# Taking up the second chunk's first two batches one iteration later, a reciprocal root moved into the strings, and row numbers read before the wait

## The chip, the cores and the metric

The kernel runs on one core of a Trainium2 chip. The metric is device time in microseconds (us), the median of several executions; lower is better. In the text PE is TensorE, DVE is VectorE, ACT is ScalarE, POOL is GpSimd and SP is SyncE.

## The reference

A small language model tower on 8 sequences of 512 tokens. Cut to what matters:

```python
params = quantum_params[token_ids]            # 36 angles per token
ev = _circuit_expvals(params)                 # 6 expectation values per token
h = ev @ post_w.T + post_b                    # 192 wide
q, k, v = split(layernorm(h) @ W_qkv + b_qkv)
h = h + softmax(q @ k.T / sqrt(192)) @ v      # per sequence
x = layernorm(h)
p, e = top_k(x @ Wg, 2)                       # 2 of 8 experts per token
h = h + sum(softmax(p) * (gelu(x @ W1[e] + b1[e]) @ W2[e] + b2[e]))
```

## The kernel before

Five instruction streams are written out by hand, one per engine, and meet only at semaphores; each engine does its stream strictly in order. A token is 32 numbers wide (six expectation values and constants), because everything 192 wide is a product with a small matrix. A batch is one sequence, four tiles of 128 tokens.

First come the circuits, in two chunks of four batches (batches 0 to 3, and 4 to 7). The second chunk's circuit is worked off in pieces beside the first chunk's attention: a part on DVE, and the strings on POOL (`pair_strings(1)`). When both are there, DVE forms the expectation values (`both_ends(1)`) and the variances (`variance1(1)`), POOL raises them to the power -1/2 (`rstd1`), and DVE scales them (`features(2)` for batch 4, `features(3)` for batches 5 to 7). Only then can batch 4 begin.

The attention is a loop over i, in which each batch passes through several iterations. For a batch b:

- iteration b-2: PE `factor(b)`, `keys(b)`; ACT copies them out; PE the first half of the scores for the maxima, DVE `row_max(b, 0)`.
- iteration b-1: the second half, `row_max(b, 1)`, `spread_max(b)`.
- iteration b: PE `queries(b)`, and the transposed scores in two halves, each followed by a `softmax` half on ACT.
- iteration b+1: PE `context(b)`, `merged(b)`; DVE `context(b)`; PE `a_transpose(b)`, `gram(b)`.
- iteration b+2: DVE `variance2(b)`, `route(b)` (the top two experts), `slots(b)`, `normed(b)`, `shares(b)`; PE `ranks(b)`; ACT `gap_exponent(b)`.
- iterations b+3 and b+4: `a2_transpose(b)`, and `residual(b, 0)` and `residual(b, 1)`.

`both_scores(bt, bs, h)` issues a half of the transposed scores of batch bt and a half of the plain scores of batch bs together, if both batches exist. In the program's lists these are the lines with `bank_b<-queries_t,keys_t` and with `bank_a<-keys_t,wt`. A batch number of 8 (BATCHES) stands for no batch.

POOL's stream beside that loop is: `rstd2(0)`, `scatter(0, 0)`, the two `rstd1` of the second chunk, then for each b `rstd2(b+1)`, `scatter(b, 1)`, `scatter(b+1, 0)` and so on. `scatter(b, k)` writes the rows of batch b, ordered by expert, in four indirect transfers; it waits for `slots(b)` and `shares(b)` (semaphore `gates_done`). `rstd2(b)` is a power over 128x4 numbers that waits for `variance2(b)`, and `normed(b)` on DVE waits for it.

Iteration 2 is special in the kernel before (`late`): batch 4 is not there yet, so its `factor`, `keys` and first scores are put at the iteration's end, behind `gram(1)`. `queries(3)` behind them waits for the copied keys of batch 4, since both use `bank_d`.

At the end come the experts: DVE makes a table of where each of 71 blocks of 128 rows begins (`table_done`), SP and ACT load the first block group when all scatters have landed (`scattered`), PE, ACT and DVE work on a block, and POOL adds the 128 results to the output in one indirect transfer per block.

Of the kernel before, what the change touches and what calls it, by code (L numbers as in the profile page):

```python
# [30 lines left out]
def build(nc, token_ids, angles, emb_two, emb_raw, qkv_w, gate_w, up_w, down_w, out):  # L31

    P = 128
# [6 lines left out]
    T = TOKENS // P  # L40
# [5 lines left out]
    STEP = 4  # L46
# [9 lines left out]
    CT = max(COUNT)  # L56
    LATE = [LAST[c] - 2 for c in range(CHUNKS - 1)]
    ANGLE_TILES = (16, 11, 5)
    ANGLE_LAST = [sum(ANGLE_TILES[:p + 1]) for p in range(len(ANGLE_TILES))]
# [19 lines left out]
    with ctx:  # L79
# [297 lines left out]
        def _(sp):  # L377
# [22 lines left out]

            def load_block(m):
                row = sp.value_load(t_i[0:1, 0, m:m + 1], min_val=0, max_val=ROWS - P)
# [6 lines left out]
            for m in range(RING * STEP):  # L409
                if m >= STEP or m % 2 == 0:  # L410
                    load_block(m)
            for m in range(BLOCKS):
                sp.wait_ge(added[m % RESULTS], 16 * (m // RESULTS) + 16)
                sp.sem_inc(landed, 1)
                if m + RING * STEP < BLOCKS:
                    load_block(m + RING * STEP)
            sp.wait_ge(h2_out, 16 * BATCHES)

        @block.gpsimd
        def _(pool):  # L420
# [33 lines left out]
            def pjoin():  # L454
                pool.wait_ge(pair_step, psteps[0])
# [51 lines left out]

            def pair_strings(c):

# [168 lines left out]
        def _(dve):  # L678
# [509 lines left out]
            for i in range(-2, BATCHES + 2):  # L1188
                late = i in LATE
# [19 lines left out]
                if i == 2:  # L1209
                    normed(0)  # L1210
                if i >= 2:
                    slots(i - 2)
                if i == 2:
                    shares(0)
                if i + 2 < BATCHES and not late:
# [12 lines left out]
                if i > 2:  # L1228
                    normed(i - 2)
                    shares(i - 2)  # L1230
# [88 lines left out]
        def _(act):  # L1319
# [76 lines left out]
            for i in range(-2, BATCHES + 4):  # L1396
                late = i in LATE
                if 0 <= i < BATCHES:
# [3 lines left out]
                if 4 <= i:  # L1402
                    h2_copy(i - 4, 0)
                if -2 < i < BATCHES - 2 and not late:
                    spread_u(i + 2)
                if 0 <= i + 1 < BATCHES:
                    spread_w(i + 1)
# [4 lines left out]
                if 4 <= i:  # L1412
                    h2_copy(i - 4, 1)
                if i + 2 < BATCHES and not late:
                    wt_copy(i + 2)
                    keys_copy(i + 2)
# [8 lines left out]
                if 2 < i < BATCHES + 2:  # L1425
                    gap_exponent(i - 2)
                if 3 <= i < BATCHES + 3:
                    a2t_copy(i - 3)
                if late:
                    wt_copy(i + 2)  # L1430
                    spread_u(i + 2)
                    keys_copy(i + 2)

# [15 lines left out]
            def up_now_copy(s):  # L1449
# [3 lines left out]
                act.copy(up_now[:, s % 2, :], bank_c[:, 0:HID]).then_inc(up_now_copied, 1)  # L1453

            up_now_copy(0)
            up_now_copy(1)
            act.wait_ge(scattered, 16 * 2 * T)
            act.wait_ge(table_done, 1)
            for m in range(1, STEP, 2):
                row = act.value_load(t_i[0:1, 0, m:m + 1], min_val=0, max_val=ROWS - P)  # L1460
                act.dma_start(xb[:, 0, m, :], routed[bass.ds(row, P), :]).then_inc(block_in[0], 16)
            xt_copy(0)
# [9 lines left out]
        def _(pe):  # L1472
# [40 lines left out]
            def keys(b):  # L1513
                pe.wait_ge(u_spread, b + 1)
                if b == 1:
                    pe.wait_ge(keys_copied, 1)
                if b >= 2:
                    pe.wait_ge(queries_copied, b - 1)
                for j in range(TILES):
# [12 lines left out]
            def queries(b):  # L1532
                pe.wait_ge(w_spread, b + 1)
                pe.wait_ge(w_rep_done, b + 1)
                pe.wait_ge(keys_copied, min(b + 2, BATCHES))
                for j in range(TILES):
# [97 lines left out]
            for i in range(-2, BATCHES + 4):  # L1634
                late = i in LATE
                if 0 <= i < BATCHES:
# [10 lines left out]
                if i + 2 < BATCHES and not late:  # L1647
# [11 lines left out]
                if late:  # L1659
# [111 lines left out]
```

## Time and profile before

| | us |
|---|---|
| median of 3 runs | 358.01 (357.54 to 358.68) |
| profiled execution, its own time | 358.93 |
| profiled execution, span of instructions | 357.2 |
| POOL busy in it | 255.8 (72%) |
| PE busy in it | 229.7 (64%) |
| DVE busy in it | 171.4 (48%) |
| ACT busy in it | 94.5 (26%) |

### The profile page before, as it was taken

The page shows a single profiled execution, that of the slowest core. Times are in us where ns is not written, and L with a number is a line of the kernel's source. Part 1 is how long each engine was busy: PE and PEld are TensorE (multiplying, and loading weights), DVE is VectorE, ACT ScalarE, POOL GpSimd, SP SyncE. Part 2 cuts the span into 40 slices and gives each one's busy share as a digit, 9 for nine tenths or more (in the row PEclk, how much of TensorE's full clock was granted, in tenths as well). Part 3 has the DMA queues.
Part 4 walks back from the last instruction along what each step waited for, and adds up shares of the span by engine and source line. Part 5 has one row for each costly group of instructions (what it writes and reads, how often), then busy time and mean ns, then how long its engine had stood idle before and what let it go on. Part 6 is the DMA issues. An engine that isn't in the chain of part 4 may idle for free. (4 is left out here: it accounts for less than half of the span.)

```text
span 357.2 us, 6148 instructions
## 1 busy us (share of the span) xinstructions
PE 229.7 (64%) x1590; PEld 155.6 (44%) x1590; DVE 171.4 (48%) x636; ACT 94.5 (26%) x223; POOL 255.8 (72%) x288
## 2 busy tenths in 40 slices
PE   0823964877126876747225379999999659989600
PEld 0613532243103443433112147777777438767500
DVE  5758997488975586654332922232322112222200
ACT  1002003255111565432014022332433122333100
POOL 5778978159958078788777508888885688888854
PEclk9999995559655899855555589999999979999955
DMA  7610049500000011101112115665554266555520
GB/s 202 171 16 6 0 175 382 231 3 0 2 6 7 6 53 59 59 31 36 55 57 80 33 17 60 68 65 62 63 57 51 29 65 64 61 65 58 57 20 0
DMA packets 28141, 22.61 MB, mean 63 GB/s; under 512 B 15434, under 2 KB 25546, under 8 KB 27787
## 3 DMA queue, kind: packets, MB, share of 16 engines
q0 software_dynamic: 13296, 7.95, 19.9%
q1 hardware_dynamic: 14524, 14.23, 12.3%
q8 instruction: 15, 0.25, 0.3%
q14 instruction: 18, 0.15, 0.1%
q10 hardware_dynamic: 288, 0.03, 0.1%
HBM read 7.25 MB, written 15.63 MB: 64 GB/s over the span
## 5 line engine op out<-in xcount | busy, mean ns | idle before, releaser
L671 POOL DMA_INDIRECT out<-up x71 | 110.0, 1550 | 40.4 <-DVE up L1310 15.5
L1700 PE MATMUL bank_b<-down,up 128*128 x426 | 87.5, 342 | 5.2 <-issue 2.3
L622 POOL DMA_INDIRECT routed<-rows,slot x64 | 62.7, 980 | 30.2 <-issue 18.1
L1700 PEld LDWEIGHTS bank_b<-down,up 128*128 128x128 f32 x426 | 69.5, 192 | 22.7 <-issue 18.8
L1310 DVE TENSOR_SCALAR up<-bank_b,up 128x192 f32<-128x192 f32 x71 | 29.7, 418 | 98.0 <-PE bank_b L1700 83.8
L440 POOL DMA_INDIRECT theta_all<-angles,ids x32 | 31.9, 996 | 10.8 <-issue 9.0
L1441 ACT ACTIVATE up<-bank_a 128x384 f32<-128x384 f32 x71 | 31.3, 497 | 2.6 <-PE bank_a L1690 2.2
L1630 PE MATMUL bank_a<-m,a2t 32*128 32x192 f32 x64 | 13.7, 510 | 24.0 <-issue 14.7
L1557 PE MATMUL bank_b<-queries_t,keys_t 32*128 32x512 f32 x64 | 23.9, 822 | 6.8 <-DVE nmax L1096 3.9
L1564 PE MATMUL bank_a<-keys_t,wt 32*128 32x512 f32 x64 | 25.2, 870 | 4.1 <-DVE nmax L1096 2.1
L1453 ACT COPY up<-bank_c 128x384 f32<-128x384 f32 x18 | 8.6, 478 | 62.9 <-PE bank_c L1679 62.9
L1096 DVE TENSOR_REDUCE nmax<-bank_a 128x2 f32<-128x1024 f32 x16 | 19.5, 1219 | 11.1 <-PE bank_a L1564 11.1
L1679 PE MATMUL bank_c<-up_all,up 128*128 128x384 f32 x36 | 16.3, 536 | 9.4 <-DVE up L1270 8.7
L1358 ACT ACTIVATE prob<-bank_b 128x1024 f32<-128x1024 f32 x16 | 16.4, 1024 | 16.1 <-PE bank_b L1557 16.1
L1630 PEld LDWEIGHTS bank_a<-m,a2t 32*128 32x128 f32 x64 | 7.2, 260 | 30.7 <-issue 23.5
L1690 PE MATMUL bank_a<-up 32*128 32x128 f32 x426 | 17.8, 295 | 0.5 <-ACT up L1447 0.4
L1690 PEld LDWEIGHTS bank_a<-up 32*128 32x128 f32 x426 | 14.5, 193 | 5.1 <-issue 4.5
L1530 PE MATMUL bank_a<-ident,w 128*128 128x128 f32 x8 | 3.1, 387 | 15.9 <-DVE w L1091 14.1
L1576 PE MATMUL bank_c<-prob,u 128*32 128x128 f32 x256 | 12.1, 348 | 1.3 <-ACT prob L1358 1.3
L1447 ACT COPY up<-bank_d 128x128 f32<-128x128 f32 x18 | 4.8, 265 | 28.8 <-PE bank_d L1672 28.8
L1366 ACT COPY hres<-bank_a 128x384 f32<-128x384 f32 x16 | 7.6, 477 | 16.2 <-PE bank_a L1630 16.2
L1679 PEld LDWEIGHTS bank_c<-up_all,up 128*128 128x128 f32 x36 | 6.6, 203 | 10.8 <-issue 8.4
(399 smaller groups left out, 370.4 us busy)
## 6 DMA issues: line engine op xcount, KB each, us to landing
routed<-pad_rows SPq DMA_DIRECT2D x8, 528.0 KB, 5.7
out<-hres SPq DMA_DIRECT2D x8, 384.0 KB
down<-down_w SPq DMA_DIRECT2D x1, 2304.0 KB, 11.6
up<-up_w SPq DMA_DIRECT2D x1, 1536.0 KB
out<-up POOLq DMA_INDIRECT x71, 3.5
up<-routed SPq DMA_DIRECT2D x69, 16.0 KB
routed<-rows,slot POOLq DMA_INDIRECT x64
up<-up_w SPq DMA_DIRECT2D x1, 780.0 KB
```

The costliest lines, as they stand in the source:

```text
L440: pool.indirect_dma_start(out=theta_all[:, t, :], out_offset=None, in_=angles, in_offset=bass.IndirectOffsetOnAxis(ids[:, b, j:j + 1], 0)) ...
L622: pool.indirect_dma_start(out=routed, out_offset=bass.IndirectOffsetOnAxis(slot[:, b, k, j:j + 1], 0), in_=rows[:, b, k, j, :], in_offset= ...
L671: pool.indirect_dma_start(out=out_rows, out_offset=bass.IndirectOffsetOnAxis(xb[:, m // STEP % RING, m % STEP, DEST:DEST + 1].bitcast(I32) ...
L1096: dve.tensor_reduce(nmax[:, b % 2, 2 * h:2 * h + 2], bank_a[:, 0:2, :], AX.X, ALU.max, negate=True).then_inc(max_done, 1)
L1310: dve.tensor_scalar(y[:, m % RESULTS, :], bank_b[:, m % 2, 0:D], xb[:, m // STEP % RING, m % STEP, SHARE:SHARE + 1], None, ALU.mult).then_ ...
L1441: act.activation(hid[:, n, :], bank_a[:, n, 0:HID], ACT.Gelu).then_inc(gelu_done, 1)
L1557: mm = pe.matmul(bank_b[:, n, :], keys_t[r, bt % 3, k * P:(k + 1) * P], queries_t[r, :], start=True, stop=True)
L1564: mm = pe.matmul(bank_a[:, n, :], wt[r, bs % 2, :], keys_t[r, bs % 3, :], start=True, stop=True)
L1630: mm = pe.matmul(bank_a[:, 2 + n, 0:D], a2t[r, :], m2[r, :], start=True, stop=True)
L1679: pe.matmul(bank_c[:, 0:HID], pick[:, s % 2].rearrange("p n f -> p (n f)"), up_all[:, :], start=True, stop=True).then_inc(picked, 1)
L1690: mm = pe.matmul(bank_a[:, n, c * P:(c + 1) * P], up_now[r, s % 2, c * P:(c + 1) * P], xt[r, 0, :], start=True, stop=True)
L1700: mm = pe.matmul(bank_b[:, m % 2, 0:D], hid[:, m % STEP, c * P:(c + 1) * P], down[:, bass.ds(first + c * D, D)], start=(c == 0), stop=(c = ...
```

## The change

Three things. The seam between the chunks (LATE = [2], CHUNK_START = [4]): batch 4 is not taken up at the end of iteration 2 but at the end of iteration 3, together with batch 5; `queries(3)` no longer waits for batch 4's keys. In iteration 3 DVE does batch 1 to its end before any row maximum of batch 4. The first `rstd2` moves from behind the strings into them. And SP and ACT read the row numbers of the first four blocks before they wait for the scatters.

```diff
             sp.sem_inc(landed, 1)
+            sp.wait_ge(table_done, 1)
+            first_rows = [block_row(m) for m in range(0, STEP, 2)]
             sp.wait_ge(scattered, 16 * 2 * T)
-            sp.wait_ge(table_done, 1)
...
+            for m, row in zip(range(0, STEP, 2), first_rows):
+                load_block(m, row)
...
                 pstep(pool.tensor_tensor(lc[:, 0, 0:2], lc[:, 0, 0:2], lc[:, 0, 2:4], ALU.add))
                 pjoin()
+                between()
                 pool.tensor_tensor(d, d, t[:, 0:5], ALU.mult)
...
-            pair_strings(1)
-            rstd2(0)
+            pair_strings(1, lambda: rstd2(0))
...
-                if i - 1 in LATE:
-                    row_max(i + 1, 0)
-                    features(3)
+                if after:
+                    features(2)
                 if 1 <= i <= BATCHES:
                     context(i - 1)
-                if 0 <= i + 1 < BATCHES:
+                if i == 2 or after:
+                    normed(i - 2)
+                if after:
+                    features(3)
+                if 0 <= i + 1 < BATCHES and not after:
                     row_max(i + 1, 1)
                     spread_max(i + 1)
...
-                if late:
+                if seam:
                     both_ends(1)
                     variance1(1)
-                    features(2)
-                if i > 2:
+                if after:
+                    row_max(i + 1, 0)
+                    row_max(i + 1, 1)
+                    spread_max(i + 1)
+                    row_max(i + 2, 0)
+                if i > 2 and not after:
                     normed(i - 2)
                     shares(i - 2)
...
                 if 2 < i < BATCHES + 2:
                     gap_exponent(i - 2)
+                if after:
+                    for b in (i + 1, i + 2):
+                        spread_u(b)
+                        wt_copy(b)
+                        keys_copy(b)
+                        if b == i + 1:
+                            spread_w(b)
...
             up_now_copy(0)
+            act.wait_ge(scattered, 16 * 2 * T)
+            for m, row in zip(range(1, STEP, 2), first_rows):
+                act.dma_start(xb[:, 0, m, :], routed[bass.ds(row, P), :]).then_inc(block_in[0], 16)
             up_now_copy(1)
-            act.wait_ge(scattered, 16 * 2 * T)
...
-                both_scores(i, i + 1, 0)
+                both_scores(i, BATCHES if after else i + 1, 0)
...
-                both_scores(i, BATCHES if late else i + 2, 1)
+                both_scores(i, BATCHES if seam or after else i + 2, 1)
                 if 1 <= i <= BATCHES:
                     gram(i - 1)
-                if 3 <= i < BATCHES + 3:
-                    a2_transpose(i - 3)
-                if late:
+                if after:
+                    factor(i + 1)
+                    keys(i + 1)
+                    both_scores(BATCHES, i + 1, 1)
+                    both_scores(BATCHES, i + 1, 0)
                     factor(i + 2)
                     keys(i + 2)
                     both_scores(BATCHES, i + 2, 1)
+                if 3 <= i < BATCHES + 3:
+                    a2_transpose(i - 3)
```

On PE, before, from the end of iteration 2 (`gram(1)`) to `merged(2)` in iteration 3:

```order
L1595 MATMUL bank_a<-var_w,at 128x96
L1530 MATMUL bank_a<-ident,w 128x128
L1520 MATMUL bank_d<-ident,u_rep 128x128 x4
L1564 MATMUL bank_a<-keys_t,wt 128x512 x2
L1537 MATMUL bank_d<-ident,w_rep 128x128 x4
L1576 MATMUL bank_c<-prob,u 32x128 x16
L1557 MATMUL bank_b<-queries_t,keys_t 128x512
L1564 MATMUL bank_a<-keys_t,wt 128x512
L1557 MATMUL bank_b<-queries_t,keys_t 128x512
L1564 MATMUL bank_a<-keys_t,wt 128x512
L1583 MATMUL bank_c<-ident,context_t 128x128
```

On PE, with the change, the end of iteration 3 from the second half of batch 3's scores to `queries(4)` and `context(3)`:

```order
L1574 MATMUL bank_b<-queries_t,keys_t 128x512 x2
L1612 MATMUL bank_a<-var_w,at 128x96
L1544 MATMUL bank_a<-ident,w 128x128
L1534 MATMUL bank_d<-ident,u_rep 128x128 x4
L1581 MATMUL bank_a<-keys_t,wt 128x512 x4
L1544 MATMUL bank_a<-ident,w 128x128
L1534 MATMUL bank_d<-ident,u_rep 128x128 x4
L1581 MATMUL bank_a<-keys_t,wt 128x512 x2
L1637 MATMUL bank_a<-ident,ev 128x128
L1554 MATMUL bank_d<-ident,w_rep 128x128 x4
L1593 MATMUL bank_c<-prob,u 32x128 x16
```

The scores of batch 3 now stand alone, and three halves of batches 4 and 5 stand alone in a row, where before only one half stood alone and the others went in pairs.

On DVE, before, the rows from the middle of `route(1)` (`mask`) to `context(2)` in iteration 3; `features(2)` stood ahead of them, in iteration 2:

```order
L1162 TENSOR_TENSOR mask<-choice,exp_f 128x64
L1166 TENSOR_TENSOR both<-mask 128x32
L1169 TENSOR_REDUCE both<-both 128x8
L1096 TENSOR_REDUCE nmax<-bank_a 128x2
L1087 TENSOR_TENSOR u<-ev,rs1 128x12x7
L1089 TENSOR_TENSOR form_s<-form_s,rs1 128x12x8
L1091 TENSOR_TENSOR w<-form_s,form_w 128x12x8
L1109 RECIPROCAL rinv<-bank_c 128x4
```

On DVE, with the change, from the same row to the scaling of batch 1's rows; the row maxima of batches 4 and 5 follow behind `shares(1)`, at the end of the iteration:

```order
L1167 TENSOR_TENSOR mask<-choice,exp_f 128x64
L1171 TENSOR_TENSOR both<-mask 128x32
L1174 TENSOR_REDUCE both<-both 128x8
L1092 TENSOR_TENSOR u<-ev,rs1 128x4x7
L1094 TENSOR_TENSOR form_s<-form_s,rs1 128x4x8
L1096 TENSOR_TENSOR w<-form_s,form_w 128x4x8
L1114 RECIPROCAL rinv<-bank_c 128x4
L1116 TENSOR_TENSOR ev<-bank_c,rinv 128x4x8
L1179 TENSOR_TENSOR gap_2<-gap,rs2 128x4
L1180 TENSOR_TENSOR rows<-ev,rs2 128x8x15
```

The row maximum of batch 4 (`nmax`) no longer stands ahead of `context(2)` and of batch 1's end.

## Rows read from the trace of the kernel before

**Rows 1.** The page's costliest groups: busy, mean ns | idle before, releaser.

```profile
L671 POOL DMA_INDIRECT out<-up x71 | 110.0, 1550 | 40.4 <-DVE up L1310 15.5
...
L1096 DVE TENSOR_REDUCE nmax<-bank_a 128x2 f32<-128x1024 f32 x16 | 19.5, 1219 | 11.1 <-PE bank_a L1564 11.1
...
L1358 ACT ACTIVATE prob<-bank_b 128x1024 f32<-128x1024 f32 x16 | 16.4, 1024 | 16.1 <-PE bank_b L1557 16.1
```

**Rows 2.** POOL's timeline: start, duration, what, [idle before it and its releaser].

```profile
101.75 1.24 POOL L622 DMA_INDIRECT routed<-rows,slot  x1 [2.94 <-DVE ev L1125]
...
110.19 1.00 POOL L615 TENSOR_TENSOR rs<-ve,minus_half 128x4 f32<-128x4 f32 x1
...
125.32 0.95 POOL L622 DMA_INDIRECT routed<-rows,slot  x1 [9.13 <-DVE ev L1125]
...
136.46 0.96 POOL L622 DMA_INDIRECT routed<-rows,slot  x1 [0.30 <-issue]
...
201.42 0.96 POOL L622 DMA_INDIRECT routed<-rows,slot  x1 [0.30 <-issue]
213.95 1.62 POOL L671 DMA_INDIRECT out<-up  x1 [11.57 <-DVE up L1310]
```

**Rows 3.** DVE's timeline, iterations 2 to 4.

```profile
98.84 0.16 DVE L1174 TENSOR_TENSOR gap<-gap,rs 128x4 f32<-128x4 f32 x1 [0.57 <-POOL rs L615]
...
100.57 0.19 DVE L1125 TENSOR_TENSOR ev<-shared 128x32 f32<-128x32 f32 x1
...
108.08 0.19 DVE L1087 TENSOR_TENSOR u<-ev,rs 128x28 f32<-128x28 f32 x1 [2.15 <-POOL rs L611]
...
108.54 0.25 DVE L1141 COPY t<-bank_a 128x96 f32<-128x96 f32 x1
...
111.24 0.22 DVE L1169 TENSOR_REDUCE both<-both 128x8 bf16<-128x40 bf16 x1
...
124.33 0.19 DVE L1125 TENSOR_TENSOR ev<-shared 128x32 f32<-128x32 f32 x1
...
127.29 0.17 DVE L1109 RECIPROCAL rinv<-bank_c 128x4 f32<-128x4 f32 x1
...
133.07 0.19 DVE L1125 TENSOR_TENSOR ev<-shared 128x32 f32<-128x32 f32 x1
```

**Rows 4.** PE's timeline: scores alone, keys, context (twice), a pair's first row, residual.

```profile
97.49 2.08 PE L1557 MATMUL bank_b<-queries_t,keys_t 32*128 32x512 f32 x4
...
109.73 1.12 PE L1520 MATMUL bank_d<-ident,u_rep 128*128 128x128 f32 x4 [0.58 <-ACT u_rep L1373]
...
114.57 1.94 PE L1576 MATMUL bank_c<-prob,u 128*32 128x128 f32 x32
116.44 1.22 PE L1557 MATMUL bank_b<-queries_t,keys_t 32*128 32x512 f32 x1
...
122.92 1.08 PE L1576 MATMUL bank_c<-prob,u 128*32 128x128 f32 x32 [0.18 <-ACT prob L1358]
...
155.27 1.01 PE L1630 MATMUL bank_a<-m,a2t 32*128 32x192 f32 x4 [3.44 <-issue]
```

**Rows 5.** ACT's timeline: a copy of keys, and the exponent of batch 1's gaps.

```profile
110.89 0.58 ACT L1336 COPY keys_t<-bank_d 128x512 f32<-128x512 f32 x1 [1.21 <-PE bank_d L1520]
...
123.21 0.21 ACT L1389 ACTIVATE gap_e<-gap 128x4 f32<-128x4 f32 x1 [0.34 <-DVE gap L1174]
```

**Rows 6.** Windows of 2 us: length, busy time of each engine, granted clock, DMA.

```profile
118.00:120.00 2.00, 1.92 (x16) 1.17 (x12) 0.99 (x3) 1.42 (x3) 0.00 (x0) 0.78 0.00 0
...
160.00:162.00 2.00, 2.00 (x10) 0.53 (x6) 0.61 (x3) 0.27 (x1) 1.58 (x2) 0.50 0.57 213
```

**Rows 7.** The start of the experts: PE's timeline.

```profile
204.92 3.45 PE L1710 MATMUL bank_a<-up_all 128*128 128x384 f32 x6
...
208.98 0.33 PE L1672 MATMUL bank_d<-ident,up 128*128 128x128 f32 x1 [0.61 <-DMA up<-routed]
```

**Rows 8.** The same, ACT's queue.

```profile
207.21 0.35 ACTq L1461 DMA_DIRECT2D up<-routed  x1
```

More of the change, by code:

```diff
@@ L57, in build @@
     LATE = [LAST[c] - 2 for c in range(CHUNKS - 1)]
+    CHUNK_START = LAST[0:CHUNKS - 1]
     ANGLE_TILES = (16, 11, 5)
@@ L399, in _, with block_row, load_block @@
                 sp.dma_start(out_view[b], hres[:, b, :]).then_inc(h2_out, 16)
-            def load_block(m):
-                row = sp.value_load(t_i[0:1, 0, m:m + 1], min_val=0, max_val=ROWS - P)
+            def block_row(m):
+                return sp.value_load(t_i[0:1, 0, m:m + 1], min_val=0, max_val=ROWS - P)
+            def load_block(m, row):
                 sp.dma_start(xb[:, m // STEP % RING, m % STEP, :], routed[bass.ds(row, P), :]
@@ L406, in _ @@
             sp.sem_inc(landed, 1)
+            sp.wait_ge(table_done, 1)
+            first_rows = [block_row(m) for m in range(0, STEP, 2)]
             sp.wait_ge(scattered, 16 * 2 * T)
-            sp.wait_ge(table_done, 1)
-            for m in range(RING * STEP):
-                if m >= STEP or m % 2 == 0:
-                    load_block(m)
+            for m, row in zip(range(0, STEP, 2), first_rows):
+                load_block(m, row)
+            for m in range(STEP, RING * STEP):
+                load_block(m, block_row(m))
             for m in range(BLOCKS):
@@ L415, in _ @@
                 if m + RING * STEP < BLOCKS:
-                    load_block(m + RING * STEP)
+                    load_block(m + RING * STEP, block_row(m + RING * STEP))
             sp.wait_ge(h2_out, 16 * BATCHES)
@@ L506, in last_string, with pair_strings @@
                 pool.tensor_tensor(of(x_exp, n)[:, 5], lc[:, 0, 0], lc[:, 0, 1], ALU.add).then_inc(last_done, 1)
-            def pair_strings(c):
+            def pair_strings(c, between):
                 n = COUNT[c]
@@ L1188, in _ @@
             for i in range(-2, BATCHES + 2):
-                late = i in LATE
+                seam, after = i in LATE, i - 1 in LATE
                 if i == 2:
@@ L1208, in _ @@
                     chain_link(1, 4)
-                if i == 2:
-                    normed(0)
                 if i >= 2:
                     slots(i - 2)
-                if i == 2:
-                    shares(0)
-                if i + 2 < BATCHES and not late:
+                if i == 2 or after:
+                    shares(i - 2)
+                if i + 2 < BATCHES and not seam and not after:
                     row_max(i + 2, 0)
@@ L1396, in _ @@
             for i in range(-2, BATCHES + 4):
-                late = i in LATE
+                seam, after = i in LATE, i - 1 in LATE
                 if 0 <= i < BATCHES:
@@ L1403, in _ @@
                     h2_copy(i - 4, 0)
-                if -2 < i < BATCHES - 2 and not late:
+                if -2 < i < BATCHES - 2 and not seam and not after:
                     spread_u(i + 2)
-                if 0 <= i + 1 < BATCHES:
+                if 0 <= i + 1 < BATCHES and not after:
                     spread_w(i + 1)
@@ L1413, in _ @@
                     h2_copy(i - 4, 1)
-                if i + 2 < BATCHES and not late:
+                if i + 2 < BATCHES and not seam and not after:
                     wt_copy(i + 2)
@@ L1453, in up_now_copy @@
                 act.copy(up_now[:, s % 2, :], bank_c[:, 0:HID]).then_inc(up_now_copied, 1)
+            act.wait_ge(table_done, 1)
+            first_rows = [act.value_load(t_i[0:1, 0, m:m + 1], min_val=0, max_val=ROWS - P)
+                          for m in range(1, STEP, 2)]
             up_now_copy(0)
+            act.wait_ge(scattered, 16 * 2 * T)
+            for m, row in zip(range(1, STEP, 2), first_rows):
+                act.dma_start(xb[:, 0, m, :], routed[bass.ds(row, P), :]).then_inc(block_in[0], 16)
             up_now_copy(1)
-            act.wait_ge(scattered, 16 * 2 * T)
[L1458 to L1461, printed above, removed]
             xt_copy(0)
@@ L1514, in keys @@
                 pe.wait_ge(u_spread, b + 1)
-                if b == 1:
-                    pe.wait_ge(keys_copied, 1)
+                if b == 1 or b - 1 in CHUNK_START:
+                    pe.wait_ge(keys_copied, b)
                 if b >= 2:
-                    pe.wait_ge(queries_copied, b - 1)
+                    pe.wait_ge(queries_copied, b if b in CHUNK_START else b - 1)
                 for j in range(TILES):
@@ L1534, in queries @@
                 pe.wait_ge(w_rep_done, b + 1)
-                pe.wait_ge(keys_copied, min(b + 2, BATCHES))
+                if b + 1 in CHUNK_START:
+                    pe.wait_ge(queries_copied, b)
+                else:
+                    pe.wait_ge(keys_copied, min(b + 2, BATCHES))
                 for j in range(TILES):
@@ L1634, in _ @@
             for i in range(-2, BATCHES + 4):
-                late = i in LATE
+                seam, after = i in LATE, i - 1 in LATE
                 if 0 <= i < BATCHES:
@@ L1646, in _ @@
                     merged(i - 1)
-                if i + 2 < BATCHES and not late:
+                if i + 2 < BATCHES and not seam and not after:
                     factor(i + 2)
```

4 lines of the change are left out of this document (removed).

## Prediction

> **What bounds the kernel now.** I read the page's groups first. The costliest are POOL's indirect transfers [rows 1]; one output transfer takes 1.55 us and POOL issues 71 of them, so from 213.95 on the experts go at POOL's pace, and all that the change can do there is to move their start.
>
> POOL's timeline ahead of it shows why they start when they do [rows 2]. From 125.32 to the last scatter at 201.42 (end 202.38) POOL never idles for more than 0.3 us ahead of a transfer: eight batches minus the first, each eight scatters and a power, 11.2 us a batch. In front of 125.32 it idles for 9.13 us, because the scatters of batch 1 wait for `shares(1)`, which DVE ends at 124.52 [rows 3]. So there is one hole on the path, and the change aims at it. What counts is not only whether this hole closes but also how late POOL is at the later gates: the scatter of batch 2 starts at 136.46 behind nothing but POOL's own work, while its gate opened at 133.26 (133.07 + 0.19) [rows 2, 3]. The slack there is 3.2 us less about 0.8 us from a gate to the transfer behind it (124.52 to 125.32), so 2.4 us. If batch 2's gate comes more than 2.4 us later than now, the change loses, however early batch 1 was.
>
> **The first power inside the strings.** DVE waits 0.57 us for it at 98.84 [rows 3]. Moved ahead of the last five string operations it is ready when `normed(0)` wants it. The strings end one power (1.0 us) later, at about 98.9; `both_ends(1)` starts near 100.7 and does not feel it. So everything behind comes 0.57 us earlier: the gate of batch 0 at 100.2 instead of 100.76, its scatters at 101.2 instead of 101.75, `rstd2(1)` done at 110.6 instead of 111.19, `scatter(0, 1)` done at 115.6 instead of 116.19 (125.32 less 9.13) [rows 2, 3].
>
> **Batch 1's gate.** DVE is free after `variance1(1)` at 105.93 (108.08 less 2.15), now 105.4 [rows 3]. `variance2(1)` and `route(1)` take 2.9 us (108.54 to 111.46), to 108.3; `features(2)` 0.46, `context(2)` 0.4, to 109.1. PE then transposes and ranks (0.8) and issues the second half of batch 3's scores, alone, 2.08 us [rows 4], to 112.0. ACT has `softmax` (1.02) [rows 1] ahead of `gap_exponent(1)` in its queue, so this starts at 113.1, and from such a start to the gate it is 1.3 us (123.21 to 124.52) [rows 3, 5]: 114.4. With 0.8 us behind a gate that is 115.2, and POOL is not free before 115.9. The hole of 9.13 us closes: the scatter of batch 1 starts 9.4 us earlier.
>
> **What is late next.** POOL comes to `rstd2(2)` at 115.9 + 4.8 = 120.7, and this waits for `variance2(2)`, which on DVE stands behind all four row maxima of the new tail of iteration 3. That tail is a chain in which engines take turns, all of it at PE's granted clock of that time. From 113.1 (ACT done with the exponent at 113.3): spread 0.3, keys 1.12, copy 0.6, a half of scores 2.08, row maximum 1.22, second half 2.08 (120.7), `factor(5)` and `keys(5)` 1.4, copy 0.6, half 2.08, row maximum 1.22, and `variance2(2)` 1.0 [rows 1, 4, 5]: 127.1. POOL stands for 6.4 us in front of `rstd2(2)`, with `scatter(1, 1)` queued behind it. Of the 9.4 us about 3 are left (the second half of batch 1 used to start 6.0 us behind the first, at 131.3; now near 128.3).
>
> **Batch 2's gate.** PE is free of the tail at 124.9. In iteration 4: transposes 0.3, queries 1.1, context 1.94, `residual` 1.0, the pair of scores 2.08, `residual` 1.0, `merged` 0.4 [rows 4], so DVE's `context(3)` at 132.3 or so. From there to the gate of batch 2 it is 6.0 us now (127.29 to 133.26) [rows 3], with PE at the higher clock. That gives 138.3 and a scatter at 139.1 against 136.46: 2.6 us later. Here the sum is taken at the lower clock throughout up to 132. From that gate on POOL is full again at 11.2 us a batch, as now, and the loss stays whole up to the experts.
>
> **The clock.** Before the seam PE runs at the lower clock: the window of 118 to 120 shows 0.78, so it rises near 118.9 [rows 6], directly behind context (114.57) and a pair of scores (116.44) [rows 4]. Scores alone did not raise it: from 160 to 162 PE is busy all the time with a half of scores alone and stays at 0.50 [rows 6]. The change takes away the pair of iteration 3: batch 3 and batches 4 and 5 are all scored alone. The first place that resembles the old one is context(3) with residual and pair, 126 to 131. I take the rise between 127 and 131. A rise at 128 instead of 131 saves half of the pair and a half of a residual, about 1 us. So 2.6 less 0.5, 2.1 us late, is the term that I use.
>
> The Trainium skill, "TensorE: Matmul & The Clock Gate", Part 1, says that activity releases the throttle, and makes no difference between matmuls that use all rows of the array and ones that use 32 of them. By that alone the clock should rise within iteration 3's busy work, and the change would gain (first rival). The row of 160 to 162 speaks against it.
>
> **The row numbers.** The last of the four loads of the first block group is issued by ACT at 207.21 [rows 8], and PE waits for it 0.61 us until 208.98 [rows 7]. With the numbers read ahead it is issued about 2 us earlier. But in front of that transpose PE does its six filler matmuls, 204.92 to 208.37 [rows 7], which start when the scatters land, as before. So only 0.6 us is gained, not 2. Its bounds are 0 (if a landing is late anyway) and 0.6. `up_now_copy(1)` moves behind the two DMAs and is first needed for the second group; it costs nothing, its cover being the whole first group (some 4 us). `up_now_copy(0)` now stands behind two reads; they fit in while PE still makes its input.
>
> **The sum.** +2.1 (batch 2's gate) less 0.6 (rows ahead) = +1.5 us. On the profiled execution, 358.93 (span 357.2), that is 360.4. That execution lies 0.9 us above the median of the runs, so on the median it is 358.0 + 1.5 = 359.5; I say 359.4. A difference below 0.3% (1.1 us) can't be told from none.
>
> **Rivals.**
>
> - *The clock rises in iteration 3's tail, by about 119 as now.* For it: PE is busy with small gaps from 109 on, as it was before 118.9. Against it: scores alone have not done it. The rule of the Trainium skill named above speaks for it. Then from 119 on two halves of scores and the pair cost 0.9 less each (2.08 against half and some), keys, queries, context (1.08 for 1.94 [rows 4]) and residuals some 2.5 together, part of it hidden behind row maxima: 5 off 2.6, so 2.4 early, and 0.6: -3.0, 355.0. If it were high from 109 on, -6.5, 351.5. All these end on the faster side; it decides when the clock is up before about 126. Chance 0.17.
> - *The loss at batch 2's gate is small*, because the clock rises at the start of iteration 4 or the hand-overs in the tail are shorter than in the rows (each of ten by 0.1 us is 1 us). Then the scatter of batch 2 is 0 to 1.5 us late, and with 0.6 the time is 357.4 to 358.9: no difference. Chance 0.30.
> - *My case*, 1.6 to 3 late, 359.0 to 360.4. Chance 0.43.
> - *The clock stays low through iterations 4 and 5.* Each iteration then costs 3 us more than the 8.7 us from gate to gate now (124.52 to 133.26 [rows 3]), more than POOL's 11.2 in sum: 4 to 5 late, 362. Against it: context and pairs come back in iteration 4. Chance 0.10.
> - *The seam does nothing*, because the gate of batch 1 is not freed (something else in ACT's or PE's queue holds it to 124). Then only the 0.6 stay and the time is 357.4, plus what the later tail costs. I see no such wait; it is part of the second case.
>
> Faster by over 0.3%: 0.17 and a little from the second case, 0.18. No difference: 0.30. Slower: 0.52. The range takes in the second and third case whole, the first down to 355.2, and the fourth up to 361.5.
>
> **What the changed kernel's profile would show.** The scatter of batch 1 starts near 116 and POOL has no 9 us hole in front of it. Instead two holes: about 6 us in front of the power of batch 2 (120.7 to 127) and about 5 us in front of batch 2's first scatter (133 to 139). The windows of granted clock are at 0.50 up to between 127 and 131. DVE's wait for the first power is gone. The last scatter ends near 204.5, the first output transfer of the experts is 11.0 us behind the last scatter's end where it was 11.57 [rows 2]. The prediction is wrong if the clock is at 1.00 at 122; if POOL does not wait at `rstd2(2)`; or if the experts' first transpose comes more than 1 us sooner behind the last scatter than now.

## The result and the profile after

| | before | after |
|---|---|---|
| median of 15 runs each | 358.28 us (357.54 to 359.72) | 359.31 us (358.20 to 360.90) |
| profiled execution, its own time | 358.93 us | 358.91 us |
| its span, granted clock of TensorE | 357.2 us, 0.810 | 357.2 us, 0.779 |

The ratio of after to before is 1.0034, with a 95% interval of 1.002 to 1.0047: about 1.0 us slower. The two profiled executions have the same span. Before's lies 0.65 us above its median and after's 0.4 us below, so the pair shows what was exchanged for what, not the net. After's fifteen runs spread over 2.7 us, and four of them lie between 360.5 and 360.9.

POOL's timeline (start, us, engine, line, operation, tiles, in brackets the idle time ahead and what ended it) shows the exchange:

```profile
116.18 0.96 POOL L628 DMA_INDIRECT routed<-rows,slot  x1 [0.30 <-issue]
...
119.97 0.95 POOL L628 DMA_INDIRECT routed<-rows,slot  x1 [0.30 <-issue]
127.03 1.04 POOL L621 TENSOR_TENSOR rs<-ve,minus_half 128x4 f32<-128x4 f32 x1 [6.10 <-DVE ve L1154]
128.27 1.07 POOL L628 DMA_INDIRECT routed<-rows,slot  x1 [0.20 <-issue]
...
137.15 0.96 POOL L628 DMA_INDIRECT routed<-rows,slot  x1 [4.02 <-DVE ev L1130]
...
202.07 0.96 POOL L628 DMA_INDIRECT routed<-rows,slot  x1 [0.30 <-issue]
214.48 1.62 POOL L676 DMA_INDIRECT out<-up  x1 [11.45 <-DVE up L1320]
```

The first row answers to 125.32 with its wait of 9.13 us in [rows 2]: the scatter of batch 1 starts 9.14 us earlier, and the hole is gone. Two new waits hold 10.12 us together, 6.10 in front of the third power and 4.02 in front of batch 2's first scatter. That scatter starts at 137.15 where it was 136.46, 0.69 us later, and about as much is left at the last one, 202.07 against 201.42.

VectorE's timeline shows which wait sets the pace. It waits for a half of scores three times over, each wait ending in a row maximum, and forms `ve`, on which POOL stands, behind the third:

```profile
114.08 0.19 DVE L1130 TENSOR_TENSOR ev<-shared 128x32 f32<-128x32 f32 x1
...
117.34 1.22 DVE L1101 TENSOR_REDUCE nmax<-bank_a 128x2 f32<-128x1024 f32 x1 [3.08 <-PE bank_a L1581]
120.83 1.23 DVE L1101 TENSOR_REDUCE nmax<-bank_a 128x2 f32<-128x1024 f32 x1 [2.26 <-PE bank_a L1581]
124.84 1.22 DVE L1101 TENSOR_REDUCE nmax<-bank_a 128x2 f32<-128x1024 f32 x1 [2.58 <-PE bank_a L1581]
...
126.78 0.17 DVE L1154 TENSOR_SCALAR ve<-var_s 128x4 f32<-128x4 f32 x1
130.00 0.18 DVE L1114 RECIPROCAL rinv<-bank_c 128x4 f32<-128x4 f32 x1 [1.09 <-PE bank_c L1600]
...
136.16 0.19 DVE L1130 TENSOR_TENSOR ev<-shared 128x32 f32<-128x32 f32 x1
```

The windows (length, busy time and instructions by engine, then the granted clock, the DMA share and GB/s) put the rise at about 127.9; before it was near 118.9 [rows 6]:

```profile
124.00:126.00 2.00, 2.00 (x10) 0.94 (x8) 1.16 (x2) 0.27 (x1) 0.00 (x0) 0.50 0.00 0
126.00:128.00 2.00, 2.00 (x37) 1.52 (x40) 1.83 (x18) 0.60 (x2) 0.97 (x1) 0.54 0.00 0
128.00:130.00 2.00, 1.97 (x17) 0.94 (x17) 0.81 (x4) 1.76 (x5) 1.50 (x3) 1.00 0.02 5
```

At the experts' start TensorE no longer waits for a load, but its fillers run wholly at the lower clock, 4.05 us where [rows 7] has 3.45:

```profile
205.58 4.05 PE L1731 MATMUL bank_a<-up_all 128*128 128x384 f32 x6
209.42 0.42 PE L1693 MATMUL bank_d<-ident,up 128*128 128x128 f32 x1
```

### The profile page after: what moved, and what is told of

It is laid out like the page before. It is cut to its first block and busy times, and to the rows that moved or that the text cites. A ratio compares the mean times of both kernels' runs of the same rounds, so it can differ in the third digit from the quotient of the medians.

```text
span 357.2 us, 6147 instructions
## 1 busy us (share of the span) xinstructions
PE 239.1 (67%) x1590; PEld 160.7 (45%) x1590; DVE 171.7 (48%) x636; ACT 95.1 (27%) x223; POOL 256.1 (72%) x288
## 3 DMA queue, kind: packets, MB, share of 16 engines
q0 software_dynamic: 13296, 7.95, 20.1%
## 5 line engine op out<-in xcount | busy, mean ns | idle before, releaser
L1721 PE MATMUL bank_b<-down,up 128*128 x426 | 88.7, 347 | 4.8 <-issue 2.0
L1721 PEld LDWEIGHTS bank_b<-down,up 128*128 128x128 f32 x426 | 71.3, 196 | 21.8 <-issue 17.9
L1581 PE MATMUL bank_a<-keys_t,wt 32*128 32x512 f32 x64 | 26.6, 915 | 6.2 <-DVE nmax L1101 3.5
L1574 PE MATMUL bank_b<-queries_t,keys_t 32*128 32x512 f32 x64 | 25.2, 867 | 5.0 <-ACT keys_t L1346 2.5
L1593 PE MATMUL bank_c<-prob,u 128*32 128x128 f32 x256 | 12.9, 366 | 1.2 <-ACT prob L1368 1.2
L621 POOL TENSOR_TENSOR rs<-ve,minus_half 128x4 f32<-128x4 f32 x8 | 8.3, 1036 | 6.3 <-DVE ve L1154 6.1
L1608 PE MATMUL bank_a<-ident,ev 128*128 128x128 f32 x8 | 3.1, 393 | 14.3 <-DVE ev L1116 13.1
```

Of the source, the lines that this page charges most:

```text
L1574: mm = pe.matmul(bank_b[:, n, :], keys_t[r, bt % 3, k * P:(k + 1) * P], queries_t[r, :], start=True, stop=True)
L1581: mm = pe.matmul(bank_a[:, n, :], wt[r, bs % 2, :], keys_t[r, bs % 3, :], start=True, stop=True)
L1721: mm = pe.matmul(bank_b[:, m % 2, 0:D], hid[:, m % STEP, c * P:(c + 1) * P], down[:, bass.ds(first + c * D, D)], start=(c == 0), stop=(c = ...
```

## The experiments

Theory: the tail of iteration three (from the chain behind batch 3's scores to the last row maximum) costs what the hole gave, and most of its price is TensorE's low clock. Rivals: the hand-overs between engines bound it; or the seam is a gain that a small edit spoils. Twelve kernels were run, and each ratio is to runs of before made beside it. Seam only, row numbers only, string only and old seam with both small edits share theirs (358.40 us). So do seam only with the scaling put back, the moved variance and the first two filled kernels (357.97), and then after with its tail filled, one filler at the experts, and the hole filled (358.79). The combined kernel had its own (358.16).

One row of POOL sums up each profile. Between batch 2's first scatter and the last one lie 64.9 to 65.1 us in all fourteen kernels below, so the first column fixes the second. Each row is one execution, while the median is over several:

| kernel | batch 2's first scatter | last scatter | first output transfer | median | ratio to before, 95% |
|---|---|---|---|---|---|
| before | 136.46 | 201.42 | 213.95 | 358.28 | |
| after | 137.15 | 202.07 | 214.48 | 359.31 | 1.0034 (1.0020 to 1.0047) |
| row numbers only | 135.27 | 200.24 | 212.69 | 357.29 | 0.9965 (0.9946 to 0.9983) |
| string only | 134.71 | 199.69 | 212.25 | 356.84 | 0.9953 (0.9937 to 0.9970) |
| old seam, both small edits | 135.17 | 200.18 | 212.59 | 356.34 | 0.9928 (0.9901 to 0.9955) |
| seam only | 138.81 | 203.72 | 216.32 | 361.22 | 1.0084 (1.0055 to 1.0113) |
| seam only, scaling put back | 136.98 | 201.88 | 214.48 | 360.44 | 1.0075 (1.0048 to 1.0103) |
| after, batch 2's variance moved | 137.19 | 202.11 | 214.51 | 359.36 | 1.0036 (1.0018 to 1.0053) |
| after, five fillers ahead of the tail | 137.00 | 201.93 | 213.07 | 359.62 | 1.0057 (1.0031 to 1.0083) |
| before, eight fillers in the hole | 136.20 | 201.19 | 213.74 | 358.11 | 0.9996 (0.9982 to 1.0011) |
| after, tail filled | 133.05 | 198.06 | 210.19 | 355.03 | 0.9895 (0.9869 to 0.9920) |
| both small, one filler at the experts | 133.71 | 198.71 | 210.48 | 355.38 | 0.9915 (0.9887 to 0.9943) |
| both small, hole filled | 131.19 | 196.32 | 208.62 | 355.72 | 0.9909 (0.9880 to 0.9937) |
| combined | 131.54 | 196.53 | 208.26 | 353.21 | 0.9831 (0.9790 to 0.9872) |

### The parts alone

The seam alone is after without the small edits; each of the others is before with what its name says.

> Only the new end of iteration three; the first power behind the strings and the row numbers behind the scatters, as before. My theory (the new tail at the low clock costs about what the closed hole gives, and the two small edits give little): 359.3 to 360.0 us, 1.0 to 1.7 over the kernel before, with POOL's two waits (in front of the third power and of batch 2's first scatter) together about 10 us. Rival (the seam itself is a gain and one of the small edits spoils it): below 358.3.

> The kernel before with only the row numbers of the first expert loads read ahead on SP and ACT. My theory: the first loads land before the three filler matmuls of TensorE end, so the 0.61 us wait in front of the first block transpose goes and nothing more: 0.2 to 0.6 us faster than before. Rival (an up copy that now stands behind two loads on ACT, and code that waits earlier, cost as much): within 0.2 us of before.

> The kernel before with only the first power inside the strings. My theory: batch 0's gate comes 0.57 us earlier at most; VectorE's chain to batch 1's gate ends in the wait for the late keys of batch 4 and the clock, which do not move with it, so 0 to 0.5 us faster. Rival (the 1.04 us power delays the expectations of the second chunk, on which keys(4) wait): 0.3 to 1 us slower.

> The kernel before with both small edits and its old seam. My theory: the sum of the two alone, 0.3 to 1.0 us faster than before, so the fastest of these four: 357.3 to 358.0. Rival (the clock of TensorE at the expert start or behind the seam moves more than the edits give): within 0.3 us of before.

The seam alone takes 361.22 us, 2.8 over before and more than I expected; the small edits give 1.1 and 1.6 us alone and 2.1 together, each more than I expected, and the old seam with both beats before and after alike. The rival in which a small edit spoils the seam fell: the seam alone loses, and with the small edits it loses less.

Why the seam alone is dearer stands in VectorE's timeline of that run:

```profile
98.78 0.16 DVE L1175 TENSOR_TENSOR gap<-gap,rs 128x4 f32<-128x4 f32 x1 [1.92 <-POOL rs L616]
98.86 0.28 DVE L1176 TENSOR_TENSOR rows<-ev,rs 128x120 f32<-128x120 f32 x1
99.06 1.22 DVE L1097 TENSOR_REDUCE nmax<-bank_a 128x2 f32<-128x1024 f32 x1
...
101.85 0.19 DVE L1126 TENSOR_TENSOR ev<-shared 128x32 f32<-128x32 f32 x1
```

The diff also moves `normed(0)` ahead of batch 3's row maximum. The wait for the first power is then 1.92 us instead of 0.57 [rows 3] and has the maximum behind it: batch 0's gate opens 1.28 us later than in [rows 3]. In after the power comes early, the wait is 1.05 us and the gate is at 100.15. Putting that line back, with the small edits still out:

```diff
-                if i == 2 or after:
-                    normed(i - 2)
                 if after:
+                    normed(i - 2)
                     features(3)
...
+                if i == 2:
+                    normed(i - 2)
                 if i >= 2:
                     slots(i - 2)
```

> The seam alone (both small edits out, as in the run of that name, 361.22 us), with the scaling of batch 0's rows put back behind the row maximum of batch 3. My theory: in the run of the seam alone VectorE waited 1.92 us for the first power with a row maximum of 1.22 us behind it, so batch 0's gate came 1.28 us later than before (102.04 against 100.76); here it comes at about 100.8, the tail starts 1.3 us earlier and the kernel takes 359.7 to 360.3 us. Rival (a wait behind takes it up): 361 us or more.

360.44 us. In the profile batch 0's first scatter is back at 101.52 from 103.03, and batch 2's comes 1.83 us earlier. The medians say less: they are 0.8 us apart as they stand, 2.8 and 2.5 over their own befores, with intervals that overlap; the two profiled executions, 360.75 and 359.16, are each the fastest of their kernel. So the price of the moved line is seen at batch 0's gate; in the time it is 0.3 to 0.8 us by the medians, which is not clear of noise.

### Where the row numbers' gain comes from

The kernel with the row numbers alone has the same work on TensorE, VectorE and POOL as before up to the experts, and still its profile has the last scatter 1.18 us earlier. The difference arises where the clock rises. In it the clock is up by about 116.3 (the window of 116 to 118 shows 0.92), in before's execution only near 118.9, so the first pair of scores takes 0.69 and 0.59 us a matmul where before's rows have 1.22 and 1.06:

```profile
114.48 1.94 PE L1581 MATMUL bank_c<-prob,u 128*32 128x128 f32 x32
116.35 0.69 PE L1562 MATMUL bank_b<-queries_t,keys_t 32*128 32x512 f32 x1
...
116.89 0.59 PE L1562 MATMUL bank_b<-queries_t,keys_t 32*128 32x512 f32 x1
...
117.42 0.33 PE L1588 MATMUL bank_c<-ident,context_t 128*128 128x128 f32 x1
```

So the place of the rise is not fixed by the work, and a difference of 1.2 us at batch 2's scatter can be one between two executions. Another pair says the same: the old seam with both small edits and the kernel with one filler at the experts are alike up to there and have 135.17 and 133.71, of which 1.27 us are there at batch 0's gate already (100.42 and 99.15). The Trainium skill, "TensorE: Matmul & The Clock Gate", Part 1, says that the monitor that sets the clock runs free of the kernel's start. The trace agrees in so far as the place varies, 118.9 against 116.3; why it does, no run here shows.

The edit's own gain hangs on the same clock. At the low one (this run, after) the first output comes 11.50 and 11.45 us behind the last scatter's end, against 11.57 in [rows 2]: 0.1 gained. In two other runs the clock rises while the fillers run. In the string's, with the numbers read late, TensorE waits for the load:

```profile
203.19 2.88 PE L1710 MATMUL bank_a<-up_all 128*128 128x384 f32 x6
207.29 0.33 PE L1672 MATMUL bank_d<-ident,up 128*128 128x128 f32 x1 [1.22 <-DMA up<-routed]
```

In the first filled kernel below, with the numbers read ahead, it does not:

```profile
205.44 2.89 PE L1734 MATMUL bank_a<-up_all 128*128 128x384 f32 x6
208.16 0.27 PE L1696 MATMUL bank_d<-ident,up 128*128 128x128 f32 x1
```

The first output is 11.61 us behind the last scatter's end in the one and 10.18 in the other: 1.4 us gained. The measured 1.1 lies between 0.1 and 1.4, but these rows don't explain it. Of the seven profiles with three fillers and the numbers read ahead, six have 11.17 to 11.50, where the five with the numbers read late have 11.57 to 11.64. And the profiled execution of this kernel takes 357.33, its median, with only 0.1 gained at the experts; what sets it apart from before's profile lies ahead of them, at the rise of the clock. Whether the edit has a part in that isn't shown.

### One wait of the tail moved

After, with `variance2(2)` formed ahead of the tail's last row maximum instead of behind it:

> The kernel after with batch 2's variance formed on VectorE ahead of the last row maximum of the tail instead of behind it. My theory (batch 2's gate decides, and the wait at the third power is only its front part): POOL's wait of 6.10 us at the power shrinks to about 3, the one in front of batch 2's first scatter grows by as much, and the time stays within 0.5 us of after. Rival (the two waits add up, each with its own price): 2 to 3 us faster than after.

359.36 us (ratio 1.0036, 1.0018 to 1.0053), after's own time. The wait went from one place to the other, and the scatter stayed within 0.04 us:

```profile
123.22 1.04 POOL L621 TENSOR_TENSOR rs<-ve,minus_half 128x4 f32<-128x4 f32 x1 [2.29 <-DVE ve L1154]
...
137.19 0.96 POOL L628 DMA_INDIRECT routed<-rows,slot  x1 [7.91 <-DVE ev L1130]
```

2.29 and 7.91 make 10.20 us, where after has 10.12. The 6.10 us in front of the power are no price of their own; batch 2's gate sets when POOL goes on.

### The clock

The fillers are matmuls whose results nobody reads, of the form

```
pe.matmul(bank_d[:, 0:256], up_all[:, 0:P], up_all[:, 0:256], start=True, stop=True)
```

The first two kernels put five into iteration three of after ahead of `a_transpose(2)`, and eight into before ahead of `factor(4)`.

> The kernel after, and in iteration three, where TensorE waits 5.15 us for the context (103.8 to 109.4), five matmuls of 256 columns that nobody reads. Nothing else moves. My theory (the tail is dear because it runs at 1.2 GHz): the clock rises before about 115 instead of at 127.9, each half of the scores takes 1.2 instead of 2.08 us, VectorE's third power and batch 2's gate come 3 us earlier or more, and the kernel takes 355.5 to 357.5 us, 2 to 4 under after. Rival (the tail is bound by the hand-overs between PE, ACT and VectorE): under 1 us gained. Third case: the fillers do not raise the clock, and nothing changes.

> The kernel before, with eight such matmuls in TensorE's wait of 8.43 us in front of factor(4) (100.2 to 108.7). My theory: the clock rises by about 112 instead of 116 to 119, so keys(4), the single scores, context(2) and the first pair take half as long, batch 1's gate comes 2 to 3 us earlier and the hole of 9.13 us shrinks by that: 355.5 to 356.5 us. Rival: POOL's hole shrinks and the time comes back at a later wait: within 0.5 us of before.

Neither gained: 359.62 us (1.0057, 1.0031 to 1.0083) and 358.11 (0.9996, 0.9982 to 1.0011). The clock did rise, and was down again where it was wanted. The filled after:

```profile
108.00:110.00 2.00, 0.97 (x11) 0.50 (x9) 1.34 (x9) 0.07 (x1) 2.00 (x2) 0.99 0.00 0
110.00:112.00 2.00, 1.61 (x9) 0.63 (x7) 0.99 (x6) 1.05 (x2) 1.81 (x2) 0.86 0.00 0
112.00:114.00 2.00, 1.12 (x4) 0.72 (x4) 1.44 (x9) 0.95 (x5) 1.39 (x3) 0.50 0.05 12
```

It was high from 108.0 to 111.4, with TensorE standing still for 1.03 us within, and low again when `keys(4)` starts at 112.53. This is one execution of 357.71 us, among the fastest of twelve that spread from 357.46 to 362.08; what the clock did in the others isn't known. In the filled before it was up from 101.3, TensorE stood still from 103.9 to 108.6, and the clock was down at 108.1. So neither kernel tested the tail at the high clock, and the next ones fill its short waits too. In after: six fillers from 103.4 on, and in the tail

```diff
                     factor(i + 1)
+                    pe.matmul(bank_d[:, 0:256], up_all[:, 0:P], up_all[:, 0:256], start=True, stop=True)
                     keys(i + 1)
+                    pe.wait_ge(exp_done, 2 * i + 2)
+                    pe.matmul(bank_b[:, 0, 0:256], up_all[:, 0:P], up_all[:, 0:256], start=True, stop=True)
                     both_scores(BATCHES, i + 1, 1)
+                    for _ in range(3):
+                        pe.matmul(bank_b[:, 0, 0:256], up_all[:, 0:P], up_all[:, 0:256], start=True, stop=True)
                     both_scores(BATCHES, i + 1, 0)
                     factor(i + 2)
                     keys(i + 2)
+                    pe.matmul(bank_b[:, 0, 0:256], up_all[:, 0:P], up_all[:, 0:256], start=True, stop=True)
                     both_scores(BATCHES, i + 2, 1)
```

> The kernel after with unread matmuls of 256 columns in each of TensorE's waits of the tail: six at 104, one in front of keys(4), one behind it, three behind the first half of batch 4's scores, one behind keys(5). In the run with five at 104 alone the clock rose at about 108 and had fallen again by 112, ahead of keys(4) at 112.53. My theory (the low clock is most of the tail's price): now it stays up, three halves of scores take 1.2 instead of 2.08 us, two groups of keys 0.6 instead of 1.1, context(3) 1.1 instead of 1.94; the third power comes 2.5 to 4 us earlier than 127.03, and the time is 355.5 to 357.5 us. Rival (the hand-overs bound it): the clock is up there, and the time within 1 us of after. Third case: the clock falls in spite of the fillers; then nothing is decided and the time is 359 to 361.

355.03 us, 0.9895 (0.9869 to 0.9920) of before. Its ratio divided by after's, 0.9895 / 1.0034, is 0.986: 5.0 us under after (4.3 as the medians stand), with fillers and the wait that guards their bank added on TensorE and nothing else changed. The clock had fallen at about 109.6 behind a wait of 3.18 us, but came back at about 116.4 instead of 127.9:

```profile
114.00:116.00 2.00, 2.00 (x7) 1.10 (x7) 0.19 (x1) 1.01 (x3) 1.57 (x2) 0.50 0.05 11
116.00:118.00 2.00, 2.00 (x9) 1.04 (x6) 1.02 (x1) 0.00 (x0) 1.51 (x2) 0.90 0.07 16
```

```profile
115.25 1.68 PE L1581 MATMUL bank_a<-keys_t,wt 32*128 32x512 f32 x4
116.86 1.56 PE L1685 MATMUL bank_b<-up_all 128*128 128x256 f32 x6
118.35 1.13 PE L1581 MATMUL bank_a<-keys_t,wt 32*128 32x512 f32 x4
...
120.90 1.13 PE L1581 MATMUL bank_a<-keys_t,wt 32*128 32x512 f32 x4 [0.29 <-ACT keys_t L1346]
```

Two halves of scores take 1.13 us each where after has 2.08 and 2.07:

```profile
118.71 2.08 PE L1581 MATMUL bank_a<-keys_t,wt 32*128 32x512 f32 x4 [1.42 <-DVE nmax L1101]
...
122.72 2.07 PE L1581 MATMUL bank_a<-keys_t,wt 32*128 32x512 f32 x4 [0.68 <-ACT keys_t L1346]
```

POOL in the filled kernel:

```profile
124.25 1.04 POOL L621 TENSOR_TENSOR rs<-ve,minus_half 128x4 f32<-128x4 f32 x1 [3.31 <-DVE ve L1154]
...
133.05 0.96 POOL L628 DMA_INDIRECT routed<-rows,slot  x1 [2.69 <-issue]
```

The third power comes 2.78 us sooner and batch 2's first scatter 4.10. Batch 1's first scatter is at 116.18 in both. So of after's 10.12 us of waits on POOL 4.1 went with the low clock, more than the seam lost, and 6.0 (3.31 and 2.69) are left: that much the hand-overs and the work itself still cost. Whether fillers that use all 128 rows brought the clock up, or the closing of the waits, these runs don't separate.

### Better versions

The old seam with both small edits was tried with one filler at the experts' start instead of three, and with fourteen fillers in the wait ahead of `factor(4)`; then with both changes, fifteen fillers, and one more on either side of `keys(4)`.

> The old seam with both small edits (356.34 us), and one filler matmul instead of three at the start of the experts. In that kernel the fillers took 4.05 us at the low clock, up to 207.5, while the loads had been issued by 203.4. My theory: the first block transpose comes 1.5 to 2.5 us earlier, the clock rises at the same place, so that the first up and down projections run low, and about half of it is left: 0.3 to 1.5 us faster than with three. Rival (the fillers bring the clock up, without them the experts run low longer): slower by 1 us or more.

> The old seam with both small edits, and fourteen unread matmuls in TensorE's wait in front of factor(4). With eight of them (before's other parts) the clock was high from 101.4 to 108.0 but TensorE stood still from 103.9 to 108.6, and the clock fell ahead of keys(4). My theory: with the wait filled to about 107 the clock is still up at keys(4), and the pieces from 109 to 118 take half as long: batch 1's gate 2.5 to 3.5 us earlier, time 353 to 354.5 us against 356.34. Rival: the single scores on 32 rows let it fall anyway: within 0.5 us of 356.3, or above it where fourteen fillers at the low clock (11.9 us) hold up factor(4).

> Old seam, both small edits, TensorE's wait in front of factor(4) filled with fifteen unread matmuls, one more in front of keys(4) and one behind it, and one filler instead of three at the start of the experts. The parts alone gave 355.38 (one filler at the experts) and 355.72 (the hole filled; its runs fell in two groups, 353.4 to 353.7 and 355.6 to 356.1). My theory: the two matmuls in the short waits keep the clock up in more executions, and the shorter start of the experts adds 1 us: 352.5 to 354.5 us. Rival (the clock falls again in most executions, or the fillers run low and hold up factor(4)): 354.5 to 355.7, the gain of the experts' start alone.

One filler: 355.38 us, 1.0 less than with three as the medians stand, 0.5 by the ratios, whose intervals overlap. In the profile the first output is 10.81 us behind the last scatter's end instead of 11.45, although `up_proj(0)` and the first down projection run low. The filled hole: 355.72, with two of six runs at 353.4 and 353.7, the profiled one among them, and four at 355.6 to 356.1; by the median it is not clear of the kernel without these fillers (356.34). In the profiled one the clock is up from 101.4 past 134. What took 1.12 us in [rows 4], and in before's

```profile
111.52 2.08 PE L1564 MATMUL bank_a<-keys_t,wt 32*128 32x512 f32 x4 [0.67 <-ACT keys_t L1336]
```

2.08 us, takes

```profile
108.26 0.66 PE L1525 MATMUL bank_d<-ident,u_rep 128*128 128x128 f32 x4 [0.58 <-ACT u_rep L1377]
109.59 1.13 PE L1569 MATMUL bank_a<-keys_t,wt 32*128 32x512 f32 x4 [0.68 <-ACT keys_t L1340]
```

and POOL's hole ahead of batch 1 is 5.14 us, 7.95 without the fillers. What the four slower runs did was not profiled; that the clock fell there is a guess. Combined: 353.21 us, 0.9831 (0.9790 to 0.9872), 4.95 under its runs of before and by the median the fastest kernel of the study. That does not make the old seam the better one: with three fillers at the experts the filled new seam takes 355.03 (0.9895) and the filled old one 355.72 (0.9909), no difference within their intervals, and the new seam was not tried with its tail filled and one filler at the experts.

## Why the prediction was right, and where it was not

**The time and its sign.** 359.4 forecast, 359.31 measured. As a difference it was 1.4 over the 358.01 known then, and 1.0 over the 358.28 of fifteen runs, small but clear of noise. By the time it is the case that I called mine; by the pair of profiles alone, with the scatter 0.7 late, it would be the second case.

**The hole closes** (step "batch 1's gate"): right. The gate was forecast at 114.4 and opened at 114.27, the scatter at 115.9 and started at 116.18.

**The tail** (step "what is late next"): right in mechanism and size. Power at 127.1 forecast, 127.03 measured; wait 6.4 against 6.10. That it is no price of its own, only the front of the wait for batch 2's gate, the moved variance showed: 10.20 us of waiting in sum against 10.12.

**Batch 2's gate**: the mechanism is right, the term was off in this profile. The scatter came at 137.15, not 139.1. I had taken `context(3)` on VectorE at 132.3 at the low clock throughout; it came at 130.00. TensorE began it at 125.98, only 0.3 us sooner than my sum has it. The rest is mostly the clock, which rose at 127.9, behind context(3) and ahead of the pair, for which I had allowed 0.5. Against before's 136.46 that is +0.7 instead of +2.1. But that row of before is from one execution, 0.65 us above its median: the kernel with the same work up to the experts has 135.27, and against it the loss is 1.9. The medians of the kernels without the small edits bear out the size of the whole step: my chain held +2.1 with the first power's 0.57 already in it, so 2.7 for the seam by itself; 361.22 less 358.40 is 2.8, and with `normed(0)` left in its place 360.44 less 357.97 is 2.5.

**The first power**: the direction was right, 0.57 forecast at batch 0's gate (100.57 in [rows 3]), 0.42 in after and 0.76 in the kernel with this edit alone. The sign that VectorE's wait for this power would be gone was wrong: it is 1.05 us in after, because the row maximum that stood ahead of it now stands behind. What the prediction had not seen is that the diff moves `normed(0)` ahead of a row maximum of 1.22 us, so the edit inside the strings is also what pays for that; without it batch 0's gate was 1.28 us later than before.

**The row numbers**: the term that failed. I took 0.6 us from one wait in one execution, in which the fillers took 3.45 us. The fillers are a cover whose length hangs on the clock: with 4.05 us, all low, 0.1 is gained, and with about 2.9, the clock rising among them, 1.4. The upper bound of 0.6 was wrong, and so was "which start when the scatters land": they start right behind `pick_up(1)`, before and after. In this profile the first output was 11.45 us behind the last scatter's end, not 11.0.

**How the errors met.** The forecast, taken apart as above, was +2.7 for the seam and -1.2 for the small edits. Measured: +2.8, and -1.9 for the small edits on top of it (361.22 to 359.31). In the two profiles 1.66 us of that are there at batch 2's first scatter (138.81 to 137.15), the first power's, most of it undoing the harm of the moved `normed(0)`; only 0.19 (11.64 to 11.45) come at the experts, where I had 0.6. The nearness of 359.31 to 359.4 is partly these errors offsetting, and partly luck within a spread of runs of 2.7 us.

**The first rival** (the clock up by 119) did not happen in after's profile, but its price was near: it gave 355.0, and the kernel in which fillers bring the clock up at 116.4 takes 355.03. TensorE is busy for 13.6 of the 16.9 us from 109.4 to 126.3 in after, and the clock stays at 0.50. By the rule of the Trainium skill that the prediction cites ("TensorE: Matmul & The Clock Gate", Part 1), that activity releases the throttle, it would have risen unaided; this trace does not bear that out. That scores on 32 rows are the reason, as the prediction supposed, no run separates, and the row of 160 to 162 that it rests on is thin: one half of scores, with TensorE idle for 1.17 us just ahead, up to 159.56.

## What to carry to other kernels

Follow one gate to the end of the chain: closing a hole of 9 us gained nothing, since a gate further on came no earlier than before, and a single row (batch 2's first scatter) foretold the last scatter to within 0.3 us in fourteen kernels. In this kernel a step made of short hand-overs ran at half of TensorE's clock from end to end, so price such a step at both levels, and try unread matmuls in its waits before giving it up. A term read from one execution, such as a wait behind fillers, has the clock of that execution in it: take its bounds from rows at both.

## What the hardware showed

- The clock of TensorE rose about 2.6 us apart (118.9 and 116.3) in one execution each of two kernels with the same work up to there, and the last scatter lies 1.2 us apart.
- It fell under work: in after with five fillers it was high at 108.0, `both_scores` ran from 109.97 to 111.1 at the high clock, and at 111.4 it was back at 1.2 GHz, with waits of 1.03 and 0.92 us on either side.
- In after, four halves of 32-row scores, with transposes between, from 109.92 to 124.8, ran at 1.2 GHz to the end. With six fillers from 103.4 on and one matmul of 128 rows and 256 columns in each of the two waits ahead of the first tail half (at 112.55 and 114.26), the clock was low from 109.6 and rose at 116.4, during that half of scores.
